# Fourth graph layer: a head's products by source tile, and the values of all sources with their three parts added on TensorE

## The chip, the cores and the metric

The kernel runs on one core of a Trainium2 chip. Its work is spread over five engines that run side by side and meet at semaphores: TensorE (PE: matmuls from SBUF into PSUM; a weight load, PEld, overlaps the matmul before), VectorE (DVE), ScalarE (ACT), GpSimd (POOL, here mostly indirect gathers) and SyncE (SP, plain transfers). Each engine takes its instructions in the order in which they are written. The metric is the device time of one execution in microseconds; the median of three runs of the kernel before is 1979.03 us (1978.99 to 1979.05).

## The reference

Eight graphs of 1024 nodes with 128 features pass four graph layers, each `x = x + layer(relu(layernorm(x)))`. Layer 1 takes a maximum over up to 25 neighbours, layers 2 and 4 are attention with one and with eight heads, layer 3 is dot-product attention. The fourth, cut to what matters (N = 1024, H = 8 heads of HD = 16):

```python
Wh = (h @ W).reshape(b, n, H, HD).transpose(0, 2, 1, 3)
e1 = einsum('bhnd,d->bhn', Wh, a1);  e2 = einsum('bhnd,d->bhn', Wh, a2)
e = e1[:, :, :, None] + e2[:, :, None, :]
e = where(adj == 0, -inf, e)
e = where(e >= 0, e, 0.2 * e)
h_prime = einsum('bhij,bhjd->bhid', softmax(e, axis=-1), Wh)
```

## The kernel before

The exponential of a leaky-ReLU score is a product of a term of the target i and one of the source j, with one pair of terms where e1 + e2 is positive and another where it is not. So the kernel needs no score matrix: for each head it makes a 0/1 matrix "positive and neighbour" (`pos`), and multiplies it with the values of the sources, scaled by their terms. The result for the non-positive side is the sum over all neighbours (a product with the mask alone) less the sum over the positive ones.

The nodes are T = 8 tiles of 128. A value row of a head has W = 17 columns (16 features and the weight itself), in two kinds (positive and other), each as a sum of three bfloat16 parts: 6 x 17 = 102 columns (`vp`). For each head and source tile j:

- ScalarE's `ramps` (line 600) writes `pos[:, head % 2, j, :]`, 1024 targets wide, from a row that TensorE has spread over all partitions (`spread_source`, line 812). `pos` and that row are held for two heads.
- VectorE's `positive` (line 1285) takes the minimum of it with the transposed mask.
- TensorE multiplies it (line 950): 8 target tiles t by 8 source tiles j, 102 columns each, into the two banks `ps_a`, which hold all eight target tiles of one head. The loop over t is outside, and the wait for a source tile (`pos_ready`) stands in the pass of t = 0.
- VectorE's `sum_head` (line 1363) adds the three parts of all eight tiles into `head_out`. TensorE may begin the next head only behind it (`head_ready`).

Beside it, once per head, TensorE makes one target tile of the "all neighbours" sums (line 963): 8 matmuls of 3 x 8 x 17 = 408 columns into `ps_m`, which VectorE's `sum_all` (line 1353) adds up by parts into `all_out`. `combine3` (lines 1374 to 1382) puts both together, GpSimd's `finish` divides and adds them to x.

Graph b's fourth layer also carries graph b+1's first layer: on TensorE, behind the heads, transposes (line 786, heads 0 and 3), the spread of crowded rows (line 775, heads 1 and 4), the linear layer (lines 795 to 797, heads 2 and 5) and the transposes of normalised features (line 807), then the projection (`project`, line 823); on VectorE folds of gathered rows (line 1172), the additions (line 1208) and moments; on ScalarE copies (lines 547 and 565) and the normalisation (line 527). `node_ends` (line 1219), in the middle of `combine3`, starts graph b+1's second layer and needs the projection. In the last graph there is none of this.

VectorE's order in head h is: pos 0 to 5, `sum_head` of head h-1 (SUM_AFTER = 5), pos 6 and 7, `sum_all` of tile h-1, then the steps of the next graph. ScalarE may write the ramps of head h once TensorE has finished head h-2 (`head_done`).

## Time and profile before

| | us |
|---|---|
| median of three runs | 1979.03 |
| the profiled execution | 1979.46 |
| its span, first to last instruction | 1977.7 |
| TensorE busy (matmuls) | 1357.7, 69% of the span |
| VectorE busy | 1440.4, 73% |
| ScalarE busy | 1129.7, 57% |
| GpSimd busy | 1008.1, 51% |

The busy shares are means over stages with different limits, so they tell little of one stage. What ends last is read from the chain of waits and, for the fourth layer, from the timeline of each engine. The third of the eight graphs stands for the middle ones; its fourth layer lies at about 800 to 886 us. The mean granted clock of TensorE over the execution is 0.869 of full; it has two levels, 2.4 GHz (1.00) and 1.2 GHz (0.50).

### The profile page before, as it was taken

To read this page: it belongs to the slowest core of one execution; us is meant where nothing else is said; L and a number is where in the kernel's file an instruction comes from. 1 tells how busy PE (TensorE), PEld (TensorE's weight loads), DVE (VectorE), ACT (ScalarE), POOL (GpSimd) and SP (SyncE) were. 2 spreads that over 40 slices of the span, in tenths; PEclk is the share of its full clock that TensorE was granted. 3 is DMA by queue.
4 is the path that set the end of the run, shared out by engine and by line. 5 is a ranking of instruction groups with operands and counts; after the bars stand their busy time and mean duration, and the time that the engine had idled before them with its cause. 6 is when DMAs were issued, how large, how long until landed. Compare 5 with 4: busy or idle time off the path is not lost.

```text
span 1977.7 us, 33218 instructions
## 1 busy us (share of the span) xinstructions
PE 1357.7 (69%) x11843; PEld 1016.5 (51%) x11843; DVE 1440.4 (73%) x4182; ACT 1129.7 (57%) x1545; POOL 1008.1 (51%) x959
## 2 busy tenths in 40 slices
PE   0002677786869677796769677796769678776875
PEld 0001455565546565565546566466446556555654
DVE  6622587879778787879678787878788875884476
ACT  1100435874569635874569635874569635983685
POOL 2777747626665447626575447626575447300000
PEclk9999788897889788897879788797889789897988
DMA  5434225103251125203251124202251114100000
GB/s 166 122 67 52 46 85 105 41 18 99 51 101 36 41 84 90 58 18 86 62 103 36 41 82 79 68 21 79 67 104 37 28 42 51 26 12 1 1 1 11
DMA packets 73915, 114.50 MB, mean 58 GB/s; under 512 B 16724, under 2 KB 50647, under 8 KB 73687
## 3 DMA queue, kind: packets, MB, share of 16 engines
q0 software_dynamic: 29696, 60.88, 17.9%
q1 hardware_dynamic: 43990, 50.95, 7.8%
q8 instruction: 99, 1.62, 0.3%
q14 instruction: 130, 1.06, 0.2%
HBM read 103.37 MB, written 8.39 MB: 57 GB/s over the span
## 4 chain that ended last, share of the span: by engine, by line
PE 31%; DVE 30%; ACT 18%; issue 12%; POOL 7%; DMA 1%; DVEq 0%; SPq 0%; POOLq 0%; ACTq 0%; another core or an unknown queue 0%
ACT pos L600 8%; POOL gathered L424 6%; PE ps_a L950 5%; PE ps_e L812 5%; PE ps_m L923 4%; DVE best_in L1069 4%; DVE pos L1285 4%; ACT vp_sb L586 3%; DVE gathered L1172 3%; PE ps_e L893 3%; PE ps_m L963 2%; PE ps_a L877 2%; PE ps_a L912 2%; ACT h L527 2%; DVE score L1056 2%
## 5 line engine op out<-in xcount | busy, mean ns | idle before, releaser
L424 POOL DMA_INDIRECT gathered<-feature_table,idx x832 | 875.3, 1052 | 470.8 <-issue 249.5
L600 ACT ACTIVATE pos<-ps_e,big_dst 128x1024 bf16<-128x1024 f32 x552 | 565.5, 1197 | 17.6 <-DVE pos L1293 12.7
L1285 DVE TENSOR_TENSOR pos<-pos,mask_t 128x1024 bf16<-128x1024 bf16 x512 | 329.1, 686 | 29.3 <-ACT pos L600 28.6
L950 PE MATMUL ps_a<-vp_sb,pos 128*128 128x102 bf16 x4096 | 264.1, 227 | 122.4 <-DVE v_sb L1263 50.5
L950 PEld LDWEIGHTS ps_a<-vp_sb,pos 128*128 128x128 bf16 x4096 | 236.2, 108 | 166.9 <-issue 99.7
L877 PE MATMUL ps_a<-vp_sb,pos 128*128 128x129 bf16 x3072 | 209.4, 233 | 63.6 <-DVE pos L1306 44.8
L418 POOL TENSOR_TENSOR all_out<-all_out,recip 128x1024 f32<-128x1024 f32 x8 | 15.5, 1936 | 458.1 <-DVE recip L1382 458.1
L877 PEld LDWEIGHTS ps_a<-vp_sb,pos 128*128 128x128 bf16 x3072 | 193.0, 104 | 81.7 <-DVE pos L1306 60.8
L1172 DVE TENSOR_TENSOR gathered<-gathered 128x128 f32<-128x128 f32 (+2 forms) x256 | 128.0, 520 | 62.0 <-DMA gathered<-feature_table,idx 57.6
L923 PE MATMUL ps_m<-pos 128*128 128x128 f32 x1024 | 139.4, 295 | 11.0 <-DVE xres L1347 11.0
L812 PE MATMUL ps_e<-h_t,src_bc 128*128 128x512 f32 x288 | 141.8, 615 | 0.0
L923 PEld LDWEIGHTS ps_m<-pos 128*128 128x128 f32 x1024 | 133.9, 211 | 12.3 <-issue 12.3
L893 PE MATMUL ps_e<-v_sb 128*128 128x512 f32 x256 | 132.1, 597 | 9.6 <-ACT v_sb L646 9.6
L1332 DVE CUSTOM_DVE_ANT_0 pos<-ps_e,pos 128x1024 f32<-128x1024 f32 x64 | 77.8, 1216 | 79.7 <-ACT pos L657 77.1
L424 POOL DMA_INDIRECT over_rows<-feature_table,over_idx x96 | 97.2, 1013 | 35.9 <-issue 35.9
L631 ACT ACTIVATE o<-ps_a 128x258 f32<-128x258 f32 x64 | 24.6, 384 | 155.6 <-PE ps_a L877 155.6
L912 PE MATMUL ps_a<-ident,pos 128*128 128x128 f32 x512 | 76.9, 299 | 50.5 <-ACT pos L650 50.4
L963 PE MATMUL ps_m<-vp_sb,mask_t 128*128 128x408 bf16 x512 | 107.9, 352 | 0.5 <-DVE vp_sb L1278 0.5
L1069 DVE MAX8 best_in<-score 128x8 f16<-128x128 f16 x512 | 105.3, 279 | 2.2
L657 ACT ACTIVATE pos<-ps_e 128x1024 f32<-128x1024 f32 x64 | 65.2, 1019 | 64.1 <-PE ps_e L894 64.1
L912 PEld LDWEIGHTS ps_a<-ident,pos 128*128 128x128 f32 x512 | 63.1, 152 | 75.4 <-ACT pos L650 69.2
L650 ACT ACTIVATE pos<-pos,neg_max 128x1024 f32<-128x1024 f32 x64 | 73.2, 1144 | 47.2 <-DVE neg_max L1336 47.2
(171 smaller groups left out, 2193.1 us busy)
## 6 DMA issues: line engine op xcount, KB each, us to landing
adj_sb<-in_adj SPq DMA_DIRECT2D x32, 1024.0 KB, 9.5
gathered<-feature_table,idx POOLq DMA_INDIRECT x832, 3.0
xin<-in_x SPq DMA_DIRECT2D x8, 512.0 KB, 5.2
x<-in_x SPq DMA_DIRECT2D x8, 512.0 KB, 3.9
feature_table<-h SPq DMA_DIRECT2D x8, 512.0 KB, 6.6
out_x<-xres SPq DMA_DIRECT2D x8, 512.0 KB
over_rows<-feature_table,over_idx POOLq DMA_INDIRECT x96, 4.9
w_sb<-in_w SPq DMA_DIRECT2D x1, 128.0 KB
```

What stands on the lines that cost most here:

```text
L424: pool.indirect_dma_start(out=out, out_offset=None, in_=tables[parity], in_offset=bass.IndirectOffsetOnAxis(ap=index, axis=0)).then_inc(do ...
L600: act.activation(pos[:, head % 2, j, :], wide_e[head % 2 if g else 1], ACT.Relu, bias=big_dst[:, j, head:head + 1], scale=STEEP).then_inc( ...
L812: last = pe.matmul(o[:, f * 512:f * 512 + 512], lhs, rhs[:, f * 512:f * 512 + 512], start=True, stop=True)
L877: last = pe.matmul(o, pos[:, part, j, rows(t)], vp[0][:, j, 0, k, part * W:part * W + W], start=(n == 0), stop=(n == 3 * T - 1))
L893: pe.matmul(o, q_t[:, rows(t)], k_t[:, c], start=True, stop=False)
L912: last = pe.transpose(tiles_a[:, j, :], e_sb[u % 2][:, rows(j)], ident[:, :])
L923: last = pe.matmul(ps_m[:, 0:C], p_t[u % 2][:, rows(j)], hp[:, j, :], start=(j == 0), stop=(j == T - 1))
L950: last = pe.matmul(tiles_a[:, t, 0:6 * W], pos[:, head % 2, j, rows(t)], vp[1][:, j, head, :, :].rearrange("p k w -> p (k w)"), start=(j = ...
L963: last = pe.matmul(ps_m[:, 0:3 * HEADS * W], mask_t[:, j, rows(head)], vp[1][:, j, :, :, W:2 * W].rearrange("p h k w -> p (h k) w"), start ...
L1069: last = dve.max(best_in[:, t % HALF, 8 * g:8 * g + 8], score[:, width * g:width * g + width])
L1172: return dve.tensor_tensor(out, a, b, ALU.max)
L1285: dve.tensor_tensor(here, here, mask_t[:, j, :], ALU.min).then_inc(pos_ready, 1)
```

## The change

Four things are done.

1. A head's products go by source tile: j is the outer loop, and each source tile is multiplied for all eight target tiles as soon as its `pos` is there. Since eight sums now stay open in two banks, they can't be started by a matmul of their own; `clear` writes zeros to each bank before the head, with a one-row matmul of 512 columns whose weights (`nothing`) are zero.
2. The values of all neighbours are added over source tiles and over the three parts on TensorE (`values_of_all`): 24 matmuls of 136 columns for a target tile, not 8 of 408. In heads 1 to 7 they stand behind source tile 5 (ALL_AFTER); in head 0 behind the spread, as before.
3. Three target tiles share the bank `ps_m`, and VectorE copies them out together (`keep_all`): tiles 0 to 2 in head 3 and 3 to 5 in head 6, behind pos 1 (KEEP_AFTER), 6 and 7 at the end. There is no `sum_all` any more.
4. `sum_head` stands behind pos 2 (SUM_AFTER; pos 3 in head 1), not behind pos 5, and at the end behind the last copy.

```diff
@@ -88,6 +88,7 @@
         pri = sb("pri", [P, N], F16)
         spare = sb("spare", [P, C])
         zero_row = spare[0:1, :]
+        nothing = sb("nothing", [1, P], BF16)
         before = sb("before", [P, P], F16)
         ones_h = sb("ones_h", [P, P], F16)
         identh = sb("identh", [P, P], F16)
@@ -286,7 +287,9 @@
 
 
         AGG_TURN, AGG_COPY, AGG_OVER, AGG_LINEAR = (0, 3), (1, 4), (1, 4), (2, 5)
-        SUM_AFTER = 5
+        SUM_AFTER = 2
+        KEEP_AFTER = 1
+        ALL_AFTER = 5
         NORM_SHIFT = (5, 7)
         PAIR_TOP = (4, 5, 6)
...
@@ -796,6 +800,11 @@
                     pe.matmul(o, agg_t[:, tile], w0_sb[:, 1, :], start=False, stop=False)
                     last = pe.matmul(o, ones[0:1, :], b0_sb[:, :], start=False, stop=True)
                 last.then_inc(linear_done, 1)
+
+            def clear(o):
+
+                pe.matmul(o, nothing[0:1, :], identb[0:1, :].unsqueeze(1).broadcast_to([1, 512 // P, P]),
+                          start=True, stop=False)
 
             def turn(b, layer, f):
                 pe.wait_ge(h_ready, b * 3 * T + T * layer + HALF * (f + 1))
@@ -940,30 +949,37 @@
 
                 pe.wait_ge(v_ready, b * GROUP_COUNT + 3)
                 W = HD + 1
+
+                def values_of_all(t):
+                    at = HEADS * W * (t % 3)
+                    for n in range(3 * T):
+                        j, k = n // 3, n % 3
+                        last = pe.matmul(ps_m[:, at:at + HEADS * W], mask_t[:, j, rows(t)], vp[1][:, j, :, k, W:2 * W],
+                                         start=(n == 0), stop=(n == 3 * T - 1))
+                    last.then_inc(all_done, 1)
+
                 for head in range(HEADS):
                     if head:
                         pe.wait_ge(head_ready, b * HEADS + head)
-                    for t in range(T):
-                        for j in range(T):
-                            if t == 0:
-                                pe.wait_ge(pos_ready, b * T * (1 + HEADS) + T * (1 + head) + j + 1)
+                    for f in range(2):
+                        clear(ps_a[:, f, :])
+                    for j in range(T):
+                        pe.wait_ge(pos_ready, b * T * (1 + HEADS) + T * (1 + head) + j + 1)
+                        for t in range(T):
                             last = pe.matmul(tiles_a[:, t, 0:6 * W], pos[:, head % 2, j, rows(t)],
                                              vp[1][:, j, head, :, :].rearrange("p k w -> p (k w)"),
-                                             start=(j == 0), stop=(j == T - 1))
+                                             start=False, stop=(j == T - 1 and t % HALF == HALF - 1))
+                        if head and j == ALL_AFTER:
+                            if head % 3 == 0:
+                                pe.wait_ge(all_ready, b * 3 + head // 3)
+                            values_of_all(head)
                     last.then_inc(head_done, 1)
                     if head + 2 < HEADS:
                         spread_source(b, 1, head + 2)
-
                     if head == 0:
 
                         pe.wait_ge(parts_done, b * GROUP_COUNT + 3)
-                    else:
-                        pe.wait_ge(all_ready, b * T + head)
-                    for j in range(T):
-                        last = pe.matmul(ps_m[:, 0:3 * HEADS * W], mask_t[:, j, rows(head)],
-                                         vp[1][:, j, :, :, W:2 * W].rearrange("p h k w -> p (h k) w"),
-                                         start=(j == 0), stop=(j == T - 1))
-                    last.then_inc(all_done, 1)
+                        values_of_all(head)
                     if has_next and head in AGG_OVER:
                         spread_over(b + 1, AGG_OVER.index(head))
                     if has_next and head in AGG_LINEAR:
@@ -975,11 +991,11 @@
                         turn(b + 1, 0, 0)
                 if has_next:
                     turn(b + 1, 0, 1)
-                    pe.wait_ge(all_ready, b * T + T)
+                    pe.wait_ge(all_ready, b * 3 + 3)
                     pe.wait_ge(head_ready, b * HEADS + HEADS)
                     project(b + 1, 0)
 
-            pe.wait_ge(consts, 11)
+            pe.wait_ge(consts, 12)
@@ -1347,12 +1363,13 @@
                 dve.scalar_tensor_tensor(out=xres[:, t, :], in0=o2[:, t % 2, :], scalar=0.0, in1=xres[:, t, :],
                                          op0=ALU.max, op1=ALU.add).then_inc(x3_ready, 1)
 
-            def sum_all(b, t):
-                dve.wait_ge(all_done, b * T + t + 1)
-                W = HD + 1
-                dve.tensor_reduce(all_out[:, t, :, :],
-                                          ps_m[:, 0:3 * HEADS * W].rearrange("p (h k w) -> p h w k", h=HEADS, k=3),
-                                          AX.X, ALU.add).then_inc(all_ready, 1)
+            def keep_all(b, g):
+
+                t0, t1 = 3 * g, min(3 * g + 3, T)
+                dve.wait_ge(all_done, b * T + t1)
+                W = HEADS * (HD + 1)
+                dve.tensor_copy(all_out[:, t0:t1, :, :].rearrange("p t h w -> p (t h w)"), ps_m[:, 0:(t1 - t0) * W])\
+                    .then_inc(all_ready, 1)
 
             def sum_head(b, head):
                 if head == 0:
@@ -1367,7 +1384,7 @@
             def combine3(b, has_next):
                 W = HD + 1
                 dve.wait_ge(head_ready, b * HEADS + HEADS)
-                dve.wait_ge(all_ready, b * T + T)
+                dve.wait_ge(all_ready, b * 3 + 3)
                 plus = head_out[:, :, :, 0:W].rearrange("p h t w -> p t h w")
                 minus = head_out[:, :, :, W:2 * W].rearrange("p h t w -> p t h w")
                 a = all_out[:, :, :, :]
@@ -1492,10 +1509,10 @@
                 for head in range(HEADS):
                     for j in range(3 if head == 1 else 0, T if head else 0):
                         positive(b, head, j)
-                        if head and j == SUM_AFTER:
+                        if head in (3, 6) and j == KEEP_AFTER:
+                            keep_all(b, head // 3 - 1)
+                        if head and j == (SUM_AFTER if head > 1 else 3):
                             sum_head(b, head - 1)
-                    if head:
-                        sum_all(b, head - 1)
                     if head == 1:
                         run_sum()
                     if has_next and head - 1 in AGG_OVER:
@@ -1506,8 +1523,8 @@
                         first_moments(b + 1, f, nxt)
                     if has_next and head in NORM_SHIFT:
                         layer_shift(b + 1, 0, NORM_SHIFT.index(head))
+                keep_all(b, 2)
                 sum_head(b, HEADS - 1)
-                sum_all(b, HEADS - 1)
                 combine3(b, has_next)
                 dve.wait_ge(v_att, ch.value)
                 dve.sem_clear(v_att)
...
```

Left out of the diff: GpSimd sets `nothing` to zero at the start, and the waits for constants count one more.

TensorE in the loop's first graph, from the last source tile of head 3 on, before (L950 are the head's products, L812 the spread for head 5, L963 the values of all, L786 the next graph's transposes):

```order
L950 MATMUL ps_a<-vp_sb,pos 128x102 [waits pos_ready]
L950 MATMUL ps_a<-vp_sb,pos 128x102 x56
L812 MATMUL ps_e<-h_t,src_bc 128x512 [waits pos_ready]
L812 MATMUL ps_e<-h_t,src_bc 128x512
L963 MATMUL ps_m<-vp_sb,mask_t 128x408 [waits all_ready]
L963 MATMUL ps_m<-vp_sb,mask_t 128x408 x7
L786 MATMUL ps_n<-ident,agg 128x128 [waits x1_ready,rest_done,agg_ready]
L786 MATMUL ps_n<-ident,agg 128x128 x3
```

The same place in the change, from source tile 5 of head 3 on (L969 products, L957 values of all, L821 spread, L790 transposes):

```order
L969 MATMUL ps_a<-vp_sb,pos 128x102 [waits pos_ready]
L969 MATMUL ps_a<-vp_sb,pos 128x102 x7
L957 MATMUL ps_m<-vp_sb,mask_t 128x136 [waits all_ready]
L957 MATMUL ps_m<-vp_sb,mask_t 128x136 x23
L967 REGISTER_ALU
L969 MATMUL ps_a<-vp_sb,pos 128x102 [waits pos_ready]
L969 MATMUL ps_a<-vp_sb,pos 128x102 x7
...
L821 MATMUL ps_e<-h_t,src_bc 128x512 [waits pos_ready]
L821 MATMUL ps_e<-h_t,src_bc 128x512
L790 MATMUL ps_n<-ident,agg 128x128 [waits x1_ready,rest_done,agg_ready]
L790 MATMUL ps_n<-ident,agg 128x128 x3
```

The 56 products behind the last wait for a source tile are gone from there; 7 follow each wait, and the values, with their wait, have moved from behind the spread to between source tiles 5 and 6.

VectorE in head 3, from pos 5 on, before (L1285 pos, L1363 `sum_head`, L1353 `sum_all`, L1208 the next graph's addition):

```order
L1285 TENSOR_TENSOR pos<-pos,mask_t 128x1024 [waits ramp_ready]
L1363 TENSOR_REDUCE v_sb<-ps_a 128x272 [waits head_done]
L1283 REGISTER_ALU
L1285 TENSOR_TENSOR pos<-pos,mask_t 128x1024 [waits ramp_ready]
...
L1285 TENSOR_TENSOR pos<-pos,mask_t 128x1024 [waits ramp_ready]
L1353 TENSOR_REDUCE all_out<-ps_m 128x136 [waits all_done]
L1208 SCALAR_TENSOR_TENSOR x<-ps_n,x 128x512 [waits residual_loaded,linear_done]
```

In the change, head 3 from pos 1 on (L1301 pos, L1371 `keep_all`, L1380 `sum_head`, L1224 the addition):

```order
L1301 TENSOR_TENSOR pos<-pos,mask_t 128x1024 [waits ramp_ready]
L1371 COPY all_out<-ps_m 128x408 [waits all_done]
L1299 REGISTER_ALU
L1301 TENSOR_TENSOR pos<-pos,mask_t 128x1024 [waits ramp_ready]
L1380 TENSOR_REDUCE v_sb<-ps_a 128x272 [waits head_done]
...
L1301 TENSOR_TENSOR pos<-pos,mask_t 128x1024 [waits ramp_ready]
...
L1224 SCALAR_TENSOR_TENSOR x<-ps_n,x 128x512 [waits residual_loaded,linear_done]
```

The sum of head 2 stands three masked products earlier, the copy of three tiles stands ahead of it, and nothing but masked products is left between it and the addition.

VectorE at the end of the heads, from the last masked product on, before (L1374 and L1376 are the first steps of `combine3`, L1219 is `node_ends`):

```order
L1285 TENSOR_TENSOR pos<-pos,mask_t 128x1024 [waits ramp_ready]
L1353 TENSOR_REDUCE all_out<-ps_m 128x136 [waits all_done]
L1034 REGISTER_ALU
L1035 SCALAR_TENSOR_TENSOR shift<-mv,rstd 128x4 [waits rstd_ready]
L1363 TENSOR_REDUCE v_sb<-ps_a 128x272 [waits head_done]
L1353 TENSOR_REDUCE all_out<-ps_m 128x136 [waits all_done]
L1374 TENSOR_TENSOR all_out<-all_out,v_sb 128x1088 [waits all_ready,head_ready]
L1376 TENSOR_TENSOR all_out<-all_out,beta 128x1088 [waits v_att]
L1219 COPY ends<-ps_a 128x3x2 [waits wh_done]
```

In the change (L1391 and L1393 `combine3`, L1235 `node_ends`):

```order
L1301 TENSOR_TENSOR pos<-pos,mask_t 128x1024 [waits ramp_ready]
L1050 REGISTER_ALU
L1051 SCALAR_TENSOR_TENSOR shift<-mv,rstd 128x4 [waits rstd_ready]
L1371 COPY all_out<-ps_m 128x272 [waits all_done]
L1380 TENSOR_REDUCE v_sb<-ps_a 128x272 [waits head_done]
L1391 TENSOR_TENSOR all_out<-all_out,v_sb 128x1088 [waits all_ready,head_ready]
L1393 TENSOR_TENSOR all_out<-all_out,beta 128x1088 [waits v_att]
L1235 COPY ends<-ps_a 128x3x2 [waits wh_done]
```

A copy of 272 columns stands ahead of the last `sum_head`, and the two `sum_all` are gone.

## Rows read from the trace of the kernel before

**Rows 1.** The page, chain that ended last, shares by engine.

```profile
PE 31%; DVE 30%; ACT 18%; issue 12%; POOL 7%; DMA 1%; DVEq 0%; SPq 0%; POOLq 0%; ACTq 0%; another core or an unknown queue 0%
```

**Rows 2.** Timeline, ScalarE, third graph: start us, length us; in brackets idle before, releaser.

```profile
829.63 16.20 ACT L600 ACTIVATE pos<-ps_e,big_dst 128x1024 bf16<-128x1024 f32 x16 [0.49 <-PE ps_e L812]
849.18 0.60 ACT L547 ACTIVATE agg_t<-ps_n 128x512 f32<-128x512 f32 x1 [3.35 <-PE ps_n L786]
...
877.71 1.65 ACT L527 ACTIVATE h<-x,shift,rstd 128x128 f32<-128x128 f32 x4 [0.89 <-DVE shift L1035]
883.45 0.60 ACT L565 ACTIVATE h_t<-ps_n 128x512 f32<-128x512 f32 x1 [4.09 <-PE ps_n L807]
```

**Rows 3.** Timeline, TensorE, third graph, heads 1 to 7 and the projection behind.

```profile
822.66 5.16 PE L950 MATMUL ps_a<-vp_sb,pos 128*128 128x102 bf16 x64 [2.62 <-DVE v_sb L1363]
...
830.96 1.02 PE L775 MATMUL ps_n<-chosen_t,over_max 128*128 128x512 f32 x2
831.81 3.28 PE L950 MATMUL ps_a<-vp_sb,pos 128*128 128x102 bf16 x64
...
838.24 0.38 PE L795 MATMUL ps_n<-w_sb,h_t 128*128 128x128 f32 x2
...
842.35 3.05 PE L950 MATMUL ps_a<-vp_sb,pos 128*128 128x102 bf16 x64
845.24 1.95 PE L812 MATMUL ps_e<-h_t,src_bc 128*128 128x512 f32 x4
847.03 1.69 PE L963 MATMUL ps_m<-vp_sb,mask_t 128*128 128x408 bf16 x8
848.55 0.60 PE L786 MATMUL ps_n<-ident,agg 128*128 128x128 f32 x4
...
875.99 0.89 PE L950 MATMUL ps_a<-vp_sb,pos 128*128 128x102 bf16 x7 [1.73 <-DVE v_sb L1363]
877.11 4.34 PE L950 MATMUL ps_a<-vp_sb,pos 128*128 128x102 bf16 x57 [0.23 <-DVE pos L1285]
...
884.10 1.61 PE L823 MATMUL ps_a<-wcat,h_t 128*128 128x130 f32 x12 [0.69 <-ACT h_t L565]
```

**Rows 4.** Timeline, VectorE, third graph.

```profile
819.72 1.89 DVE L1285 TENSOR_TENSOR pos<-pos,mask_t 128x1024 bf16<-128x1024 bf16 x3
...
824.14 2.07 DVE L1172 TENSOR_TENSOR gathered<-gathered 128x768 f32<-128x768 f32 x4
...
875.77 1.28 DVE L1285 TENSOR_TENSOR pos<-pos,mask_t 128x1024 bf16<-128x1024 bf16 x2
876.97 0.57 DVE L1353 TENSOR_REDUCE all_out<-ps_m 128x136 f32<-128x408 f32 x1
...
881.50 1.01 DVE L1363 TENSOR_REDUCE v_sb<-ps_a 128x272 f32<-128x816 f32 x1 [3.88 <-PE ps_a L950]
...
883.70 1.29 DVE L1374 TENSOR_TENSOR all_out<-all_out,v_sb 128x1088 f32<-128x1088 f32 x1
...
886.24 0.23 DVE L1219 COPY ends<-ps_a 128x6 f32<-128x6 f32 x2
```

**Rows 5.** Timeline, ScalarE, last graph.

```profile
1903.68 53.45 ACT L600 ACTIVATE pos<-ps_e,big_dst 128x1024 bf16<-128x1024 f32 x53
```

**Rows 6.** Timeline, VectorE, last graph.

```profile
1956.68 1.28 DVE L1285 TENSOR_TENSOR pos<-pos,mask_t 128x1024 bf16<-128x1024 bf16 x2
...
1965.40 1.29 DVE L1374 TENSOR_TENSOR all_out<-all_out,v_sb 128x1088 f32<-128x1088 f32 x1
```

**Rows 7.** TensorE by window: us; busy (instructions); granted clock; DMA share; GB/s.

```profile
811.15:815.97 4.82, 4.82 (x57) 0.50 0.22 38
...
842.35:845.24 2.89, 2.89 (x65) 1.00 0.25 67
```

**Rows 8.** Line 894 alone: duration ns least/median/most, first and last start.

```profile
L894 PE MATMUL ps_e<-nmask,ident_big x128: 379/379/379, 284.8 to 1863.4; 128*128 128x512 bf16 x128
```

**Rows 9.** The page, groups: busy us, mean ns of one | idle before.

```profile
L950 PEld LDWEIGHTS ps_a<-vp_sb,pos 128*128 128x128 bf16 x4096 | 236.2, 108 | 166.9 <-issue 99.7
```

7 lines of the change are left out of this document (4 added, 3 removed).

## The prediction

> **What bounds the kernel now.** I read the chain of waits first. No engine owns it: TensorE has 31% of the span, VectorE 30%, ScalarE 18% [rows 1]. So the fourth layer has to be read stage by stage; I took the third of the eight graphs, whose fourth layer runs from about 800 to 886 us, in the order of time on the three engines. Heads are 0 to 7; a head's ramps (ScalarE, line 600) feed its masked products (VectorE, line 1285, "pos"), these feed 64 TensorE products (line 950), and line 1363 adds those up (sum_head).
>
> ScalarE: 16 ramps in 16.20 us, 1.01 us each or 8.1 us for a head, almost back to back. It waits twice: 0.49 us for the row that TensorE spreads for head 3, 3.35 us before head 5 for TensorE's transposes of the next graph [rows 2]. TensorE: from head 2 to the end (831.81 to 881.45 us) it hardly stops, since it also carries the next graph's first layer [rows 3]. VectorE waits 3.88 us before the last sum_head: the last pos ends at 877.05, and only then can 57 of head 7's 64 products start, because the loop finishes a target tile before it begins the next and the first tile needs all eight source tiles. They take 4.34 us, the sum follows at 881.50, and the next graph's node_ends starts at 886.24 [rows 3, 4]. That is the price of the present order, paid in every graph.
>
> In the last graph nothing of a next graph is in the way. There 53 ramps run without a gap, so ScalarE alone sets the pace, and only the tail from the last pos (ends 1957.96) to the combination (1965.40) can shrink [rows 5, 6].
>
> **The change, part by part.** *Products by source tile.* The 64 products stay, but after a head's last pos only 8 are left. 64 took 2.89 us at full clock, 45 ns each; 57 took 4.82 at half, 85 ns each [rows 7]. So 56 products leave the tail: 2.5 us at full clock, 4.7 at half.
>
> *Clearing.* Two matmuls with 512 columns ahead of each head. At the 0.45 ns a column of the 102-column products that is 0.46 us a pair; from above, the 512-column bfloat16 record of 379 ns [rows 8] gives 0.76. Neither form with one row of weights is in the trace, and no clearing is free, so there is no gain below. I take 0.46: the record has a start-up in it that neighbours hide, as the 102-column products show.
>
> *Values of all.* 24 matmuls of 136 columns replace 8 of 408: 3264 columns either way. The 8 take 1.52 us from their start to the next job [rows 3]; 24 at 0.45 ns a column are 1.47. The upper bound is that every one waits for its own weights: 108 ns a load [rows 9], 2.6 us. I take 1.5, because the 102-column products also load weights each time and pass at 45 ns, so the loads are hidden under still shorter matmuls. The Trainium skill's page "TensorE: Matmul & The Clock Gate" (section "Back-to-back issue gap") states about 81 ns for a load and a matmul of 128 columns; 24 of them would make 1.94 us. The trace's 45 ns for 102 columns speaks against it.
>
> *Adding the parts.* VectorE loses eight sums of 0.57 us [rows 4] and gets three copies, of 408, 408 and 272 columns. At most a copy costs what the sum of the same 408 inputs costs, 0.57, the third two thirds of that or a little more; from below, nothing. I take the upper end, 1.6 us against 4.6. The first two copies lie where VectorE has ramps in stock, the third runs beside head 7's last products: not on the path. One more memset at the start lies beside the first loads: nothing, at most some tenths of a microsecond once.
>
> *sum_head after pos 2 instead of 5.* It frees the bank earlier, but VectorE is strictly in order: if head h-1's products are late, pos 3 to 7 of head h, the copies and the next graph's steps queue behind the wait. I count that below.
>
> *The walk, third graph.* (1) Head 1's pos 3 starts at 819.72 as before [rows 4] and ends at 820.35. sum_head(0) is next, not two pos later, so TensorE begins head 1 at 821.45, not 822.66. (2) VectorE: sum_head 1.0, four pos 2.5, the fold 2.3 (its first four steps 2.07 [rows 4]), three pos 1.9, sum_head(1) 1.0, hence 829.2. TensorE's head 1 (0.46 + 2.9 + 1.5 at full clock) is ready for it at 826.4; at half clock, as the 5.16 us of before [rows 3], not before some 829 us, which would cost 1 to 1.6 us. (3) From 829.2 TensorE has six heads of 4.86 (29.2), four spreads of 1.79 (7.2), two first-layer products of 4.11 (8.2), one spread of the crowded rows (0.85), two transposes (1.2), each from its start to the next start [rows 3]: 46.7. ScalarE and VectorE keep ahead of that. Where sum_head waits for TensorE (by this walk about 1 us in heads 4 and 7) it costs TensorE 0.5, in head 7, where no spread covers it. That gives 876.4. The same jobs without the clearing and the last values add up to 42.5 in the kernel before, yet it took 49.6; 3.6 of the difference are the 1.73 and 0.23 us of idle time and the half clock of the last products [rows 3], the rest short waits for pos. I carry 1.0 of that rest over: 877.4. (4) sum_head 1.0, then 2.54 to node_ends as now (883.70 to 886.24) [rows 4]: 881.1. The other branch, normalising, turning and projecting the next graph's features, ends at about 880.9: pos 7 at 875, 1.65 of normalising, the transposes behind TensorE's 877.4, a 0.60 copy, 2.1 of projection (12 of its 16 matmuls take 1.61) [rows 2, 3]. So node_ends goes from 886.24 to 881.1: 5.1 us less.
>
> Seven graphs at 5.1 are 36. The last one has the tail alone: last pos at 1957.96, 8 products (0.7 at half clock), sum_head 1.0, combination at about 1960 instead of 1965.40; 0.6 off, because the values of head 7, now ahead of the last two source tiles, may run at half clock there: 4.8. Together 40.5. The profiled execution took 1979.46 us (span 1977.7), 0.43 above the median of 1979.03; 1979.5 - 40.5 = **1939**.
>
> **Rivals.** *A, dearer TensorE work.* TensorE becomes the engine that ends last in heads 2 to 7, so each microsecond added per head costs six per graph. If a matmul of 136 columns takes 80 ns (between 61 and 108), values cost 1.95, six heads 2.7 more; the gain is 2.4 a graph, 3.5 in the last: 20, so 1959. At 108 ns it would all be gone (6.7 against 5.1). The 81 ns of the Trainium skill's page named above would be this rival. Against it: 45 ns with a load each. 17%.
>
> *B, slower: the clock.* Products are handed out in eights, with waits between. In the kernel before the clock fell to half where TensorE had stood idle for 1.7 us and more: the 57 products ran at half behind the 1.73 us wait, head 1's 64 began at half behind 2.62 [rows 3]. If heads 6 and 7 run at half in each graph, their 9.7 us of work take 9.7 more; less the 5.1, a graph is 4.6 longer: seven make 32, so 2012. It decides from about 5 us of work per graph at half. The Trainium skill's page "TensorE: Matmul & The Clock Gate" (section "A second HAM failure mode: psum-queue depth-cycling") tells of such a clock that swings because TensorE idles briefly between groups of matmuls. Against it: by the walk TensorE is behind from 829 on and finds its pos ready, so it does not idle between the eights. 7%.
>
> *C, VectorE in order.* If each head's sum_head waits for its products and holds up pos 3 to 7, the gain at the end is paid back ahead of it (0.7 us in each of seven handovers takes the 5.1), and the change does not do what it says: 1976 to 1982, 1979 in the middle. Against it: head h-1's last 8 products come 0.4 us after its last pos, three pos ahead of the sum. 6%.
>
> *D, more.* If the 1.0 carried over and the 0.5 in head 7 are nothing, and ScalarE sets the pace as in the last graph, its waits of 3.84 and about 3.5 of the tail go: 7.3 a graph, 5.5 in the last, 57 together: 1922. 10%.
>
> **How the numbers follow.** Forecast 60%, own range 1926 to 1955 (clearing at 0.76, six per graph, takes 1.8 x 7 = 13 off the gain; head 1 at half clock up to 11 in all; without the carried 1.0 it is 7 better). A 17, D 10, B 7, C 6. The range is 1920 to 1967, from D's middle over most of A; outside are B, C, A's upper end and a part of D, under 2 in 10. A measurement here tells about 0.2%, 4 us, from no change. Faster by more than that: the forecast, A but for a hundredth or so, D, and a hundredth of C: 87%. Within 0.2%: 6%. Slower: 7%.
>
> **What would show it.** Right: in the middle graphs 8, not 57, products between the last pos and the last sum_head; VectorE's 3.88 us wait under 2; the 3.35 us wait of ScalarE about 1.5 to 2; TensorE busy without a gap of over 1 us in heads 2 to 7 at granted clock 1.00; values about 1.5 us a head; node_ends 5 us earlier. Wrong: values of 2 us and more (A), half clock in heads 5 to 7 (B), VectorE waits for head_done in most heads with pos late (C), ScalarE without a wait (D).

## The result, and the profile after the change

| | before | after |
|---|---|---|
| median, us | 1979.01 (1977.28 to 1979.05, 4 runs) | 1953.57 (1950.62 to 1955.38, 4 runs) |
| profiled execution, us; its span | 1979.46; 1977.7 | 1950.62; 1948.7 |
| ratio to before | 1 | 0.9874, 95% interval 0.9861 to 0.9886 |

The change makes the kernel 25.4 us faster, 1.3%. I had forecast 1939, a gain of 40; so the direction and the engine were right and about 15 us of gain are missing.

To see where, I cut each graph in two. The *stretch* runs from the ScalarE row that opens layer four (beta, 128x64) to the VectorE row that opens the next graph's node_ends; the *rest* runs from there to the next graph's layer four. For the third graph these are the two marks, before and after (timelines of ScalarE and VectorE; columns as in the rows ahead: start, length, operation, idle time before and what ended it); the end before is 886.24 [rows 4]:

```profile
800.02 0.24 ACT L574 ACTIVATE beta<-ends 128x64 f32<-128x64 f32 x1
```

```profile
790.90 0.24 ACT L578 ACTIVATE beta<-ends 128x64 f32<-128x64 f32 x1
```

```profile
873.25 0.23 DVE L1235 COPY ends<-ps_a 128x6 f32<-128x6 f32 x2
```

| graph | 1 | 2 | 3 | 4 | 5 | 6 | 7 | 8, to the end |
|---|---|---|---|---|---|---|---|---|
| stretch before | 84.71 | 86.23 | 86.22 | 86.23 | 86.23 | 86.24 | 86.71 | 89.4 |
| stretch after | 82.34 | 82.34 | 82.35 | 82.33 | 82.35 | 82.33 | 82.33 | 86.8 |
| shorter by | 2.37 | 3.89 | 3.87 | 3.90 | 3.88 | 3.91 | 4.38 | 2.6 |
| rest before | 134.92 | 139.10 | 135.73 | 138.99 | 135.70 | 125.38 | 120.83 | |
| rest after | 136.12 | 139.54 | 136.10 | 139.55 | 136.09 | 125.79 | 121.75 | |
| longer by | 1.20 | 0.44 | 0.37 | 0.56 | 0.39 | 0.41 | 0.92 | |

The stretches give 28.8 us, the rests take back 4.3, which leaves 24.5. The two profiled spans differ by 29.0, because the first layer four starts 4.5 us earlier after (350.56 against 355.06). I do not count that part as the change's: nothing that runs up to there was changed but one small memset, and in those experiments below whose code is the same up to there it starts anywhere from 351.0 to 354.6. So the change is worth 24.5 us in the trace, close to the 25.4 of the medians. In the changed kernel the stretches of the seven graphs agree within 0.02 us, which makes the stretch the sharper measure for the experiments.

**TensorE, third graph, after.** The graph starts 9.1 us earlier than in the kernel before, so add 9.1 to compare with [rows 3]:

```profile
812.26 0.60 PE L806 MATMUL ps_a<-identb,nothing 1*128 1x512 bf16 x2 [1.65 <-DVE v_sb L1380]
812.79 3.28 PE L969 MATMUL ps_a<-vp_sb,pos 128*128 128x102 bf16 x48
815.86 2.38 PE L957 MATMUL ps_m<-vp_sb,mask_t 128*128 128x136 bf16 x24
818.09 0.89 PE L969 MATMUL ps_a<-vp_sb,pos 128*128 128x102 bf16 x16
...
821.55 0.60 PE L806 MATMUL ps_a<-identb,nothing 1*128 1x512 bf16 x2
822.08 2.34 PE L969 MATMUL ps_a<-vp_sb,pos 128*128 128x102 bf16 x48
824.26 1.73 PE L957 MATMUL ps_m<-vp_sb,mask_t 128*128 128x136 bf16 x24
825.83 0.88 PE L969 MATMUL ps_a<-vp_sb,pos 128*128 128x102 bf16 x16
...
864.48 0.60 PE L806 MATMUL ps_a<-identb,nothing 1*128 1x512 bf16 x2 [0.65 <-DVE v_sb L1380]
...
868.75 0.88 PE L969 MATMUL ps_a<-vp_sb,pos 128*128 128x102 bf16 x16
869.47 0.61 PE L816 MATMUL ps_n<-ident,h 128*128 128x128 f32 x4
```

Head 2 starts at 821.55. From there to 863.8 TensorE is never idle, it waits 0.65 us ahead of head 7, and the last product ends at about 869.5. A full-clock head is 0.53 (clearing) + 2.18 (48 products) + 1.57 (values) + 0.72 (16 products) = 5.0 us. Head 1, above it, is not a full-clock head: its 48 products take 3.07 us and its values 2.23. The granted clock by window (last three columns: clock, DMA share, GB/s) answers to [rows 7]:

```profile
812.30:813.00 0.70, 0.70 (x7) 0.28 (x8) 0.70 (x2) 0.70 (x2) 0.39 (x2) 1.00 0.00 0
814.00:815.00 1.00, 1.00 (x16) 1.00 (x13) 1.00 (x3) 1.00 (x2) 0.70 (x2) 0.50 0.06 20
816.00:817.00 1.00, 1.00 (x11) 1.00 (x10) 0.93 (x5) 1.00 (x2) 0.92 (x1) 0.50 0.22 62
```

The clock is full (2.4 GHz) when head 1 begins and falls to half (1.2 GHz) about 1.7 us into it. Two idle stretches of 2.22 and 1.65 us stand ahead of head 1; whether they are why it falls is taken up with the experiments.

**VectorE, third graph, after**, to set beside [rows 4]:

```profile
819.01 1.01 DVE L1380 TENSOR_REDUCE v_sb<-ps_a 128x272 f32<-128x816 f32 x1 [0.25 <-PE ps_a L969]
...
826.03 0.58 DVE L1371 COPY all_out<-ps_m 128x408 f32<-128x408 f32 x1 [1.03 <-PE ps_m L957]
...
863.41 1.01 DVE L1380 TENSOR_REDUCE v_sb<-ps_a 128x272 f32<-128x816 f32 x1 [1.20 <-PE ps_a L969]
864.34 3.09 DVE L1301 TENSOR_TENSOR pos<-pos,mask_t 128x1024 bf16<-128x1024 bf16 x5
...
868.95 0.44 DVE L1371 COPY all_out<-ps_m 128x272 f32<-128x272 f32 x1 [1.46 <-PE ps_m L957]
869.67 1.01 DVE L1380 TENSOR_REDUCE v_sb<-ps_a 128x272 f32<-128x816 f32 x1 [0.28 <-PE ps_a L969]
```

The 3.88 us wait ahead of the last sum_head has become 1.46 (for head 7's values, ahead of the copy) and 0.28. What stands between the last masked product (it ends at 867.43) and the last sum_head is not 57 products, but not 8 either: it is nearly all of the 24 matmuls of the values and 16 products, since the values stand between source tiles 5 and 6 and TensorE is behind. VectorE, ahead of TensorE, now also waits 1.03 us (copy) and 1.38 us (the next graph's addition) in head 3, and 1.20 us for the sum_head in heads 4 and 7. **ScalarE** waits 0.78 us before head 3's ramps and 2.79 before head 5's, where it waited 0.49 and 3.35 [rows 2]; its copy of the next graph's turned features, which began at 883.45 behind a wait of 4.09 us, begins at 870.13 now, 4.2 us earlier after the shift:

```profile
820.79 16.18 ACT L604 ACTIVATE pos<-ps_e,big_dst 128x1024 bf16<-128x1024 f32 x16 [0.78 <-PE ps_e L821]
839.76 0.60 ACT L551 ACTIVATE agg_t<-ps_n 128x512 f32<-128x512 f32 x1 [2.79 <-PE ps_n L790]
...
870.13 0.60 ACT L569 ACTIVATE h_t<-ps_n 128x512 f32<-128x512 f32 x1 [0.88 <-PE ps_n L816]
```

**The last graph**, beside [rows 5, 6]. ScalarE's 53 ramps run without a gap as before. VectorE's last masked product ends at 1931.4, and the combination starts at 1936.40:

```profile
1930.69 0.69 DVE L1301 TENSOR_TENSOR pos<-pos,mask_t 128x1024 bf16<-128x1024 bf16 x1 [0.31 <-ACT pos L604]
1934.64 0.44 DVE L1371 COPY all_out<-ps_m 128x272 f32<-128x272 f32 x1 [3.25 <-PE ps_m L957]
1935.36 1.01 DVE L1380 TENSOR_REDUCE v_sb<-ps_a 128x272 f32<-128x816 f32 x1 [0.28 <-PE ps_a L969]
1936.40 1.29 DVE L1391 TENSOR_TENSOR all_out<-all_out,v_sb 128x1088 f32<-128x1088 f32 x1
```

```profile
1927.34 1.03 PE L806 MATMUL ps_a<-identb,nothing 1*128 1x512 bf16 x2 [2.78 <-DVE v_sb L1380]
1928.30 4.26 PE L969 MATMUL ps_a<-vp_sb,pos 128*128 128x102 bf16 x48
1932.36 2.24 PE L957 MATMUL ps_m<-vp_sb,mask_t 128*128 128x136 bf16 x24
1934.44 0.88 PE L969 MATMUL ps_a<-vp_sb,pos 128*128 128x102 bf16 x16
```

TensorE idles 2.78 us ahead of head 7 (there is no head 8 to spread and no next graph to turn). Its clock is at half from 1926.7 to 1933.5: the clearing takes 0.96 and the 48 products 4.06 us, and the values (2.08, about half of them at half clock) lie between the last masked product and the last 16 products, which run at full clock.

### The profile page after: what moved, and what is told of

Its sections match the earlier page's. It is cut to its first block, busy times and chain, and to the rows that moved or that the text cites. A ratio compares the mean times of both kernels' runs of the same rounds, so it can differ in the third digit from the quotient of the medians.

```text
span 1948.7 us, 35437 instructions
## 1 busy us (share of the span) xinstructions
PE 1364.6 (70%) x12963; PEld 1057.9 (54%) x12995; DVE 1423.3 (73%) x4142; ACT 1128.9 (58%) x1545; POOL 1000.2 (51%) x960
## 4 chain that ended last, share of the span: by engine, by line
PE 43%; DVE 24%; ACT 17%; issue 10%; POOL 4%; DMA 0%; SPq 0%; DVEq 0%; POOLq 0%; ACTq 0%; another core or an unknown queue 0%
PE ps_a L969 8%; PE ps_e L821 7%; ACT pos L604 6%; PE ps_m L932 5%; PE ps_m L957 4%; DVE best_in L1085 4%; POOL gathered L428 4%; PE ps_e L902 3%; ACT vp_sb L590 3%; PE ps_a L921 3%; DVE gathered L1188 2%; ACT h L531 2%; PE ps_a L886 2%; PE ps_a L832 2%; DVE score L1072 2%
## 5 line engine op out<-in xcount | busy, mean ns | idle before, releaser
L1301 DVE TENSOR_TENSOR pos<-pos,mask_t 128x1024 bf16<-128x1024 bf16 x512 | 330.2, 688 | 23.3 <-ACT pos L604 22.6
L886 PEld LDWEIGHTS ps_a<-vp_sb,pos 128*128 128x128 bf16 x3072 | 194.6, 104 | 81.5 <-DVE pos L1322 60.6
L969 PEld LDWEIGHTS ps_a<-vp_sb,pos 128*128 128x128 bf16 x4096 | 215.1, 104 | 30.9 <-DVE pos L1301 17.3
L969 PE MATMUL ps_a<-vp_sb,pos 128*128 128x102 bf16 x4096 | 230.3, 220 | 0.0
L821 PE MATMUL ps_e<-h_t,src_bc 128*128 128x512 f32 x288 | 141.4, 614 | 0.0
L957 PE MATMUL ps_m<-vp_sb,mask_t 128*128 128x136 bf16 x1536 | 116.2, 233 | 17.2 <-DVE vp_sb L1294 17.2
L957 PEld LDWEIGHTS ps_m<-vp_sb,mask_t 128*128 128x128 bf16 x1536 | 106.6, 100 | 23.8 <-DVE vp_sb L1294 23.8
L635 ACT ACTIVATE o<-ps_a 128x258 f32<-128x258 f32 x64 | 24.5, 384 | 157.1 <-PE ps_a L886 157.1
```

The lines of the kernel that those rows point to most:

```text
L821: last = pe.matmul(o[:, f * 512:f * 512 + 512], lhs, rhs[:, f * 512:f * 512 + 512], start=True, stop=True)
L886: last = pe.matmul(o, pos[:, part, j, rows(t)], vp[0][:, j, 0, k, part * W:part * W + W], start=(n == 0), stop=(n == 3 * T - 1))
L957: last = pe.matmul(ps_m[:, at:at + HEADS * W], mask_t[:, j, rows(t)], vp[1][:, j, :, k, W:2 * W], start=(n == 0), stop=(n == 3 * T - 1))
L969: last = pe.matmul(tiles_a[:, t, 0:6 * W], pos[:, head % 2, j, rows(t)], vp[1][:, j, head, :, :].rearrange("p k w -> p (k w)"), start=Fals ...
L1301: dve.tensor_tensor(here, here, mask_t[:, j, :], ALU.min).then_inc(pos_ready, 1)
```

## The experiments

The medians are each set against runs of the kernel before on the same chip (1978.1 to 1979.2 us). The stretch is that of the first six graphs or, where the first differs, of the second to the sixth.

| kernel | median, us | ratio to before | stretch, us |
|---|---|---|---|
| before | 1979 | 1 | 86.2 |
| changed kernel | 1953.6 | 0.9874 (0.9861 to 0.9886) | 82.34 |
| products by source tile, values as before | 1951.6 | 0.9862 (0.9846 to 0.9879) | 82.06 |
| values and copies alone | 1979.3 | 1.0007 (0.9997 to 1.0017) | 86.3 |
| early sum_head alone | 1978.2 | 1.0002 (0.9992 to 1.0011) | 86.1 |
| changed, sum_head late again | 1978.2 | 1.0002 (0.9992 to 1.0011) | 85.3 to 86.9 |
| changed, clearing twice | 1974.3 | 0.9978 (0.9968 to 0.9987) | 86.99 |
| changed, no clearing | 1937.7 | 0.9792 (0.9776 to 0.9809) | 79.0 to 80.1 |
| changed, TensorE kept busy ahead of head 1 | 1948.0 | 0.9842 (0.9826 to 0.9859) | 80.83; 82.4 and 84.0 |
| changed, values ahead of each head | 1930.7 | 0.9750 (0.9734 to 0.9766) | 79.57 |
| the same, no clearing | 1937.1 | 0.9793 (0.9776 to 0.9809) | 80.3 to 80.9 |
| the same, no clearing, bias with all rows | 1935.7 | 0.9782 (0.9766 to 0.9799) | 80.5 to 81.2 |
| values ahead, early normalisation | 1926.6 | 0.9742 (0.9726 to 0.9758) | 78.95 |
| the same, bias with all rows | 1929.3 | 0.9754 (0.9736 to 0.9772) | 77.82 or 79.5 to 79.9 |

### Which part of the change is it?

**Products by source tile, values as before.** The clearing, the order of the products and the early sum_head stay; the eight matmuls of 408 columns and VectorE's eight sums come back.

```diff
-                        if head and j == ALL_AFTER:
-                            ...
-                            values_of_all(head)
...
                     if head == 0:
                         pe.wait_ge(parts_done, b * GROUP_COUNT + 3)
-                        values_of_all(head)
+                    else:
+                        pe.wait_ge(all_ready, b * T + head)
+                    values_of_all(head)          # 8 matmuls of 408 columns; VectorE: sum_all(b, head - 1)
```

> The changed kernel with the values of all done as in the kernel before: eight matmuls of 408 columns behind each head's spread, added up by VectorE (eight sums of 0.57 us). Products by source tile, clearing and the early sum_head stay. The changed kernel takes 1953.6 us, the kernel before 1979. Theory P (the gain comes from the order of the products alone; the form of the values and VectorE's lighter adding lie beside other work): 1950 to 1960 us, stretch from the start of layer four to node_ends 82 to 83.2 (82.34 in the changed kernel, 86.2 before). Rival R (VectorE's 3 us less of adding is a good part of the gain): 1965 to 1975, stretch 84 to 85.5.

It ran 1951.6 us with a stretch of 82.06. So theory P holds: the whole gain is in the order of the products (with its clearing) and the early sum. Its tail in the third graph, VectorE's timeline:

```profile
870.64 1.01 DVE L1376 TENSOR_REDUCE v_sb<-ps_a 128x272 f32<-128x816 f32 x1
872.28 0.58 DVE L1366 TENSOR_REDUCE all_out<-ps_m 128x136 f32<-128x408 f32 x1 [0.64 <-PE ps_m L955]
```

The last sum_head does not wait at all here, since no values stand ahead of the last products; the sum of the values follows after a wait of 0.64 us.

**Values and copies alone.** Products by target tile, no clearing, sum_head late.

```diff
-                    for j in range(T):
-                        last = pe.matmul(ps_m[:, 0:3 * HEADS * W], ...)      # 8 of 408 columns
+                    values_of_all(head)                                       # 24 of 136 columns
...
-                    if head:
-                        sum_all(b, head - 1)
+                    if head in (3, 6):
+                        keep_all(b, head // 3 - 1)
```

> The kernel before with the values of all as in the changed kernel (24 matmuls of 136 columns behind a head's products, three copies by VectorE), but products by target tile, no clearing, and sum_head after the sixth masked product as before. Theory P (VectorE's adding was beside other work, the 3.88 us wait ahead of the last sum_head stays): 1976 to 1980 us, stretch 85.8 to 86.4. Rival R (the lighter VectorE shortens every head): 1962 to 1972, stretch 84 to 85.5. If 24 matmuls were dearer than 8, above 1980.

1979.3 us: nothing, as theory P has it. VectorE adds 3 us less and gains nothing by it; at the last sum_head it waits longer than before (VectorE, third graph):

```profile
881.38 1.01 DVE L1377 TENSOR_REDUCE v_sb<-ps_a 128x272 f32<-128x816 f32 x1 [4.37 <-PE ps_a L968]
```

4.37 us here, 3.88 before [rows 4].

**The early sum_head alone**, in the kernel before:

```diff
-                        if head and j == SUM_AFTER:
+                        if head and j == (2 if head > 1 else 3):
                             sum_head(b, head - 1)
```

> The kernel before with nothing changed but the place of sum_head: head h-1's sum after the third masked product of head h (the fourth for head 1) instead of the sixth. Products by target tile, no clearing, values and their sums as before. Theory T (the early sum and the order by source tile only pay together: after the last masked product 57 products still wait, 2.3 to 3.9 us of VectorE's wait): stretch from the start of layer four to node_ends 84 to 86 (86.2 before, 82.3 in the changed kernel), 1964 to 1978 us. Rival U (the early sum alone is the gain): stretch under 83, 1950 to 1957 us.

1978.2 us, ratio 1.0002. Theory U falls, and T's 1964 to 1978 was still too hopeful. TensorE begins head 1 earlier, 21.4 us behind the start of layer four instead of 22.6, but then meets masked products that are not there yet, and the last wait is the old one to the hundredth (VectorE, third graph):

```profile
880.13 1.01 DVE L1363 TENSOR_REDUCE v_sb<-ps_a 128x272 f32<-128x816 f32 x1 [3.88 <-PE ps_a L950]
```

**The changed kernel with sum_head late again.**

```diff
-        SUM_AFTER = 2
+        SUM_AFTER = 5
...
-                        if head and j == (SUM_AFTER if head > 1 else 3):
+                        if head and j == SUM_AFTER:
```

> The changed kernel with sum_head(h-1) after the sixth masked product of head h, as in the kernel before, instead of after the third or fourth. Theory P (TensorE paces heads 2 to 7 and gets its bank later: head 1 starts 1.2 us later, and each of the following heads whose products TensorE has finished early waits for two or three masked products more): stretch 84 to 86, 1965 to 1980 us. Rival S (the early sum matters for nothing, the order of the products is all): stretch 82.2 to 82.8, 1952 to 1957.

1978.2 us, ratio 1.0002, stretch 85.3 in three of the first six graphs and 86.9 in the other three, in which the clock falls to half inside head 3: over the whole execution the gain is gone. TensorE now waits for its bank again, 2.85 us ahead of head 1 and 1.1 to 1.2 ahead of heads 5 and 7 (first line), and the first copy, which stands ahead of the late sum in VectorE's order, waits 2.38 us for values that TensorE reaches only then (second line; third graph):

```profile
824.45 0.60 PE L806 MATMUL ps_a<-identb,nothing 1*128 1x512 bf16 x2 [2.85 <-DVE v_sb L1380]
```

```profile
838.27 0.58 DVE L1371 COPY all_out<-ps_m 128x408 f32<-128x408 f32 x1 [2.38 <-PE ps_m L957]
```

So neither half, as built here, does anything by itself (early sum alone 1.0002, order and values without it 1.0002), and together they make 26 us. By target tile, a bank that is free early is of no use, since the first tile needs all eight masked products. By source tile, products that could start early wait for the bank: in the third graph head 1 starts 1.2 us later than in the changed kernel, head 5 another 1.2, head 7 another 0.5, and node_ends 3.0. This kernel also pays for clearing and keeps the copies where they are in the change; the order by source tile with the late sum and without these two was not run, so whether it would gain something there is open.

### Does TensorE pace heads 2 to 7?

**Clearing twice.**

```diff
                     for f in range(2):
+                        clear(ps_a[:, f, :], True)      # the same matmul, closed by a stop flag
                         clear(ps_a[:, f, :])
```

> The changed kernel with every clearing matmul issued twice (a pair more per head). The changed kernel takes 1953.6 us; a clearing pair takes 0.53 us there at full clock. Theory P (TensorE alone paces heads 2 to 7 of the first seven graphs, every microsecond of work in them counts): six heads x 0.53 = 3.2 us a graph, 22 in seven graphs, about 1 in the last graph's head 7: 1976 us; the stretch from the start of layer four to node_ends goes from 82.34 to 85.5 us. Rival Q (VectorE's order or ScalarE's ramps set the pace, TensorE has slack): at most 5 us more, 1954 to 1959, stretch under 83.

1974.3 us, 20.7 above the changed kernel. In the first six graphs the stretch is 4.65 longer, not 3.2. The 1.45 more is the clock: TensorE had no idle time in the 22 us ahead, and yet the clock falls and head 3's 48 products take 3.8 us instead of 2.2 (timeline, and the clock by window, third graph):

```profile
840.98 1.02 PE L806 MATMUL ps_a<-identb,nothing 1*128 1x512 bf16 x4
841.93 3.94 PE L970 MATMUL ps_a<-vp_sb,pos 128*128 128x102 bf16 x48
```

```profile
841.00:842.00 1.00, 1.00 (x8) 0.33 (x6) 0.79 (x2) 1.00 (x2) 0.91 (x1) 1.00 0.24 66
843.00:844.00 1.00, 1.00 (x15) 1.00 (x13) 1.00 (x5) 1.00 (x2) 0.69 (x2) 0.50 0.20 53
```

The rests are 1.1 to 1.4 us shorter in the first five graphs, and the last graph is 2.4 us shorter, since its head 7 runs at full clock here; so the time came out a little under the forecast all the same. Theory P stands: work added to TensorE in heads 2 to 7 counts in full. Q falls.

**No clearing.** The first product in each bank carries the start flag. The Trainium skill's page "PSUM — Partial Sum Buffer" (section "The four PSUM rules") says how that can do: the flag clears a mark on each word of the bank and leaves the data beside its own output as they are, and a later product without the flag overwrites a word whose mark is clear. No row of the trace shows this by itself.

```diff
-                    for f in range(2):
-                        clear(ps_a[:, f, :])
...
-                                             start=False, stop=(...))
+                                             start=(j == 0 and t % HALF == 0), stop=(...))
```

> The changed kernel without the clearing matmuls; the first product in each of the two banks carries the start flag instead, the output stays the same. Theory P (TensorE paces heads 2 to 7): 6 x 0.53 = 3.2 us less a graph, of which ScalarE's waits (3.6 us a graph) leave room for nearly all: 2.5 to 3.2 a graph, 18 to 22 in seven graphs, and about 1 in the last (its clearing at half clock): 1931 to 1935 us, stretch from the start of layer four to node_ends 79.1 to 79.8. Rival Q (TensorE has slack): within 4 us of 1953.6, stretch above 81.5.

1937.7 us, some us short of theory P's 1931 to 1935. In the first two graphs the stretch is 78.96, 3.4 us less. That looks like the 3.2 us of clearing, but it is not: 1.5 of it is the clock. In this kernel head 1 runs at full clock in all seven graphs, with 2.67 and 1.73 us of idle time ahead of it in the third (48 products in 2.2 us to the start of the values, not 3.07; timeline, and the clock by window):

```profile
808.95 2.36 PE L967 MATMUL ps_a<-vp_sb,pos 128*128 128x102 bf16 x48 [1.73 <-DVE v_sb L1378]
```

```profile
809.00:811.00 2.00, 2.00 (x45) 2.00 (x46) 2.00 (x4) 2.00 (x3) 1.52 (x2) 1.00 0.14 33
```

The clearing itself gave 1.9 of its 3.2 us; then TensorE waits, 1.11 us for its bank ahead of head 7 and for masked products inside it. So in the changed kernel ScalarE and VectorE are only about 2 us a graph behind TensorE. In the next four graphs the stretch is 80.0; there the clock fell to half behind head 7 and the next graph's projection paid for it (third graph; its 12 products took 1.61 us in [rows 3], here 2.21, and node_ends waits for them):

```profile
864.39 2.21 PE L832 MATMUL ps_a<-wcat,h_t 128*128 128x130 f32 x12 [0.69 <-ACT h_t L569]
```

```profile
867.50 0.24 DVE L1233 COPY ends<-ps_a 128x6 f32<-128x6 f32 x2 [1.82 <-PE ps_m L832]
```

### Is it the clock that delays head 2?

**TensorE kept busy ahead of head 1**, by products of no use:

```diff
+                def nothing_new(n):
+                    for i in range(n):
+                        pe.matmul(ps_m[:, 408:510], mask_t[:, i % T, 0:P], identb[:, 0:102], start=True, stop=True)
...
+                        nothing_new(36)          # ahead of the wait for parts_done, head 0
...
+                        nothing_new(32)          # behind head 0's turn of the next graph
```

> The changed kernel with products of no use (36 and 32 matmuls of 102 columns into columns of ps_m that nobody reads) in TensorE's two idle stretches ahead of head 1 (2.2 and 1.65 us). Theory K (these idle stretches are why the granted clock falls to half inside head 1, and that is why head 2 starts 1.45 us later than predicted): clock 1.00 through head 1, its 48 products 2.2 instead of 3.07 us, its values 1.6 instead of 2.23, head 2 starts 1.5 us earlier and node_ends with it: stretch 80.8 to 81.0 instead of 82.34, seven graphs 10 us: 1943 us. Rival L (head 2's start is set by VectorE, which folds and sums in order, whatever TensorE's clock): stretch 82.0 to 82.4, 1951 to 1954. Rival M (the clock falls all the same): head 1 as before, 1953.6 or some us above.

Four of the first six graphs have a stretch of 80.83 to 80.84, 1.5 less than 82.34, as theory K has it: head 1 runs at full clock (third graph; 2.2 us for 48 products to the start of the values), and head 2 starts 1.5 us earlier in its graph:

```profile
813.51 2.36 PE L973 MATMUL ps_a<-vp_sb,pos 128*128 128x102 bf16 x48
815.71 1.73 PE L961 MATMUL ps_m<-vp_sb,mask_t 128*128 128x136 bf16 x24
```

In the first and the sixth graph head 1 runs at full clock too, but the clock falls later, in head 3 and in the sixth also in head 6, with no idle time in the 19 us before, and the stretch is 82.4 and 84.0. So 5.6 us of the 10 came out. L falls: VectorE did not hold head 2. That head 1's clock is what delays head 2 is shown. That the two idle stretches are why it falls is not: without clearing the same stretches, 2.67 and 1.73 us long, stood ahead of head 1 and the clock did not fall.

**Values ahead of each head.** Head h's values are computed before TensorE waits for its bank, and the copies stand behind the last masked product of heads 2, 5 and 7.

```diff
                     if head:
+                        if head % 3 == 0:
+                            pe.wait_ge(all_ready, b * 3 + head // 3)
+                        values_of_all(head)
                         pe.wait_ge(head_ready, b * HEADS + head)
...
-                        if head in (3, 6) and j == KEEP_AFTER:
-                            keep_all(b, head // 3 - 1)
...
+                    if head in (2, 5, 7):
+                        keep_all(b, head // 3)
```

> The changed kernel with the values of tile h ahead of head h's clearing, before TensorE waits for the bank, and the three copies behind the last masked product of heads 2, 5 and 7. Theory P with the tail of the last graph set by head 7's values (2.1 us at half clock after the last masked product): the 0.65 us wait ahead of head 7 is filled in seven graphs (4.5 us), the last graph ends 2 to 3 us earlier: 1946 to 1948 us, stretch 81.7 instead of 82.34. Rival Q (VectorE in order paces): the copies and the sums wait as before, 1951 to 1955, stretch 82.2 or more.

1930.7 us: 16 us better than my own theory P. I had counted the wait ahead of head 7 and the last graph's tail, and overlooked head 1. There the values fill the 1.65 us of idle time, and the clock stays full through head 1, so head 1 is done 3.1 us earlier in its graph (24.8 us behind the start of layer four, 27.9 in the changed kernel), half by the work moved into the wait and half by the clock. Third graph:

```profile
807.97 1.73 PE L957 MATMUL ps_m<-vp_sb,mask_t 128*128 128x136 bf16 x24
809.79 0.60 PE L806 MATMUL ps_a<-identb,nothing 1*128 1x512 bf16 x2
810.32 3.09 PE L972 MATMUL ps_a<-vp_sb,pos 128*128 128x102 bf16 x64
```

The stretch is 79.57 in the first six graphs, 2.77 less. In the seventh it is 82.58, no gain: TensorE idles 1.34 us ahead of head 2, and the clock is at half in that head. The last graph is 3.3 us shorter. The tail's other branch ends last now: node_ends waits 0.53 us for the projection of the next graph's features:

```profile
868.00 0.24 DVE L1234 COPY ends<-ps_a 128x6 f32<-128x6 f32 x2 [0.53 <-PE ps_m L832]
```

### Towards a faster kernel

**Values ahead and no clearing**, the two edits above together.

> The changed kernel without the clearing matmuls (start flag on the first product of each bank) and with the values of tile h ahead of head h, copies behind heads 2, 5 and 7. The values ahead of the heads alone measured 1930.7 us (stretch 79.57), the missing clearing alone 1937.7 (stretch 78.96 to 80). Theory P+K (with TensorE's work cut, ScalarE's ramps pace; its last waits of 0.75 us go, and what is left is the tail: normalising, turning and projecting the next graph): stretch 78.3 to 79.2, 1921 to 1928 us. Rival N (TensorE then waits in the last heads and the clock falls to half in head 7, as it did without clearing): stretch 79.6 to 80.5, 1930 to 1937.

1937.1 us, no better than without clearing alone and 6 us worse than with the values ahead alone. Rival N has the time, at its edge, but puts the fall in the wrong place. With 3 us less to do, TensorE waits 0.45 and 0.47 us for masked products in head 7, is done with the head at full clock, and then waits 1.70 us for the next graph's normalised features (0.80 with clearing). In that wait, or up to 0.2 us behind it, the clock falls in each of the seven graphs. The 12 products of the projection take 2.97 us instead of 1.61 [rows 3], and node_ends waits 3.67 us for them (third graph):

```profile
862.80 1.11 PE L816 MATMUL ps_n<-ident,h 128*128 128x128 f32 x4 [1.70 <-ACT h L531]
864.60 2.97 PE L832 MATMUL ps_a<-wcat,h_t 128*128 128x130 f32 x12 [0.69 <-ACT h_t L569]
```

```profile
868.47 0.23 DVE L1232 COPY ends<-ps_a 128x6 f32<-128x6 f32 x2 [3.67 <-PE ps_m L832]
```

**The bias with all rows**, in that kernel: I suspected the first layer's products, because one in three of them uses one row of weights, and behind them the clock had fallen without any idle time (clearing twice, TensorE kept busy).

```diff
-                    last = pe.matmul(o, ones[0:1, :], b0_sb[:, :], start=False, stop=True)
+                    last = pe.matmul(o, share[:, :], b0_sb[:, :], start=False, stop=True)   # 1/128, 128 equal rows
```

> The kernel without clearing and with the values ahead of each head (1937.1 us, stretch 80.3 to 80.9, clock at half in head 7 of every graph although TensorE had not been idle for 9 us before it fell), with the first layer's bias added by a product with all 128 rows (128 equal rows of the bias times 1/128) instead of one row. The output stays the same. Theory X (products with one row of weights leave most of the array unused, and that is why the clock falls behind the first layer's products): clock 1.00 in head 7, its projection 1.4 instead of 2.75 us, stretch 78.3 to 78.8, 1922 to 1926 us. Rival Y (it falls for another reason, the stretches of waiting for masked products in head 7 or the float32 products as such): 1934 to 1939 us, clock as before.

1935.7 us; the clock falls behind head 7 as before. This does not test theory X, for two reasons. The expectation's premise, no idle time for 9 us ahead of the fall, is wrong: in the kernel it starts from, the fall lies in or right behind the 1.70 us wait just shown. And the product with all rows is also much cheaper, so TensorE got a new wait of 2.09 us ahead of head 7 (second line):

```profile
846.41 0.39 PE L803 MATMUL ps_n<-b_sb,share 128*128 128x128 f32 x2
...
857.38 2.56 PE L972 MATMUL ps_a<-vp_sb,pos 128*128 128x102 bf16 x48 [2.09 <-DVE v_sb L1379]
```

**Values ahead, and an earlier normalisation**, with clearing, against the 0.53 us:

```diff
+                    if has_next and head == HEADS - 1:
+                        ramps(b, 1, head, range(0, 5))
+                        layer_deviation(b + 1, 0, 1)
+                        ramps(b, 1, head, range(5, T))
...
+                        if has_next and head == HEADS - 1 and j == 6:
+                            layer_shift(b + 1, 0, 1)
```

> The kernel with the values ahead of each head (1930.7 us, stretch 79.57), in which also the second half of the next graph's first normalisation gets its deviation after five of head 7's ramps instead of behind all, and its shift behind the seventh masked product. There the projection, at the end of that normalisation, kept node_ends waiting 0.53 us. Theory V: that wait goes, stretch 79.0, 0.5 us in seven graphs: 1926 to 1928 us. Rival W (the 0.5 us of ScalarE's work put between the ramps delays head 7's last ramps by as much, or the clock falls elsewhere): stretch 79.4 to 80, 1930 to 1934 us.

1926.6 us, stretch 78.95 in six graphs (80.53 in the seventh): theory V, and the fastest kernel of this study, 2.6% faster than before. The last sum_head still waits 1.11 us for TensorE, and node_ends for nothing.

**The same with all rows in the bias** (and, in the last graph alone, 40 products of no use ahead of head 7's values).

> The kernel with the values ahead of each head and the early normalisation (1926.6 us, stretch 78.95, clearing kept), with two additions: the first layer's bias by a product with all 128 rows, which takes two times 1.35 us a graph off TensorE (2.68 instead of 4.03 us for a half), and in the last graph alone 40 products of no use ahead of head 7's values, where TensorE idled 1.8 us. The output stays the same. Theory P (TensorE still ends last in head 7 by 1.1 us, so its lighter work counts until ScalarE's ramps pace): stretch 78.0 to 78.5, 1920 to 1924 us. Rival N (with less work TensorE waits in head 7 and the clock falls to half there, as in the two kernels without clearing): stretch 79.5 to 81, 1930 to 1938 us.

1929.3 us: both theories, by turns. In graphs 3 and 5 the clock stays full and the stretch is 77.82, the shortest seen; in graphs 1, 2, 4 and 6 it falls to half behind head 7, after waits of 0.3 to 0.8 us, and the stretch is 79.5 to 79.9. Together that is no gain. The 40 products of no use changed nothing either: the last graph takes 83.58 us, 83.50 without them.

## Why the prediction was right, and where it was not

**Right: the bound, the mechanism and most of the sizes.** TensorE paces heads 2 to 7: doubling the clearing lengthened the stretch by all of its TensorE time and a fall of the clock, and leaving it out shortened the heads until, after about 2 us, TensorE waited for others. The 56 products no longer wait for the last masked product; the sign that I had named, 8 products behind it, did not come (16 and the values), though the walk itself had TensorE 2.4 us behind there and it was 2.2. Values cost 1.57 us at full clock against my 1.5, 65 ns each and not the 81 of the Trainium skill's page "TensorE: Matmul & The Clock Gate" (section "Back-to-back issue gap") that I had set beside rival A; that rival is out. The lighter adding is worth nothing, as the walk had it: two kernels show it. Step 1 of the walk had head 1 at 821.45, and it came at 821.37 in the old count. Step 3, from head 2's start to the last product, was 46.7 + 0.5 + 1.0 = 48.2 us; the trace has 47.92. Inside it the parts shifted: the clearing 0.53 instead of 0.46, a head 5.0 instead of 4.86, the crowded spread 0.96 instead of 0.85, with smaller ones the other way 0.6 for the graph; the 1.0 that I had carried for short waits was not waits but mostly this. Step 4 was 3.7 us and came out at 3.8. The waits of about 1 us for the sum in heads 4 and 7 are there (1.20), and the one in head 7 costs TensorE 0.65 where I had 0.5. VectorE's last wait went under 2 us as announced; ScalarE's before head 5 is 2.79 and not 1.5 to 2, which fits head 2's late start, the next point.

**Wrong: step 2 of the walk.** I let head 2 start at 829.2, with head 1 at full clock. It started at 830.66 in the old count, because the clock fell inside head 1. I had written that case down, with its price of 1 to 1.6 us, and did not take it, although the nearest row spoke for it: in the kernel before, head 1's 64 products took 5.16 us, 3.4 of them at half clock, behind such a wait [rows 3]. (They did not begin at half, as I wrote: the clock fell 0.5 us into them.) The run with TensorE kept busy shows that the clock in head 1 is the cause, 1.5 us a graph, and the run without clearing, at full clock there, agrees. With step 3 a little shorter than forecast, a middle graph is 1.2 us short of the 5.1. One more thing in step 2 was luck: I took 829.2 from VectorE's order, but TensorE runs into head 2 without a gap, from head 1 over two spreads. With head 1 at full clock that way happens to take just as long: with TensorE kept busy head 2 starts at 829.15 in the old count.

**Wrong: "paid in every graph".** I read one graph and multiplied by seven. In the first graph the wait ahead of the last sum_head was not 3.88 but 2.27 us, because the 57 products ran there at full clock (VectorE, kernel before):

```profile
435.02 1.01 DVE L1363 TENSOR_REDUCE v_sb<-ps_a 128x272 f32<-128x816 f32 x1 [2.27 <-PE ps_a L950]
```

So there was less to win there: 2.37 instead of 5.1. The graphs' shortfalls against 5.1 add up to 9.5 us: 1.2 in each of five, 2.7 in the first, 0.7 in the seventh.

**Wrong: the last graph.** Of 4.8 us 2.6 came. I had put 0.6 on the values of head 7 running at half clock. In fact the clearing and the 48 products run at half too, so the values begin 1.0 us after the last masked product and take 2.1, and the last 16 products, at full clock, take 0.9: 4.0 us from the last masked product to sum_head where I had 0.7 and a margin of 0.6.

**Not in the prediction at all: the rests**, 4.3 us. Their code is unchanged. In the first place where the third graph's rest falls back by 0.2 us, the eight products that follow the turn of the third layer's features took 5.59 us before and 5.81 after, and the clock's half stretches lie at other moments there. Over the kernels run here, a rest between the same two graphs differs by 1.6 to 2.7 us. That it is the clock throughout is not shown.

40.5 forecast, less 9.5, 2.2 and 4.3, is the 24.5 of the trace.

**The rivals.** Rival B (half clock in heads 6 and 7) did not come in the first seven graphs of the changed kernel; a half clock behind head 7 is what held back both kernels without clearing. Rival C is there as waits of 1.0 to 1.4 us on VectorE in heads 3, 4 and 7; only the one in head 7 costs TensorE time (0.65 us). With the sum put back to its late place the whole gain goes, by a way that I had not priced: VectorE in order and TensorE's bank hold each other up.

## What to carry to other kernels

Two edits that each remove one of two conditions for the same start (here the operand's order and the free bank) can be worth nothing apart and everything together, as they were here; measure them as a pair before throwing either away. Put work that depends on nothing into an engine's waits, not into its stream: moved ahead of each head, the values gave 23 us on top of the change, at head 1 half of it by the clock. And where an engine's clock follows its work, taking work off it can make it slower: try each saving with the clock's rows beside it, in every repetition, not in one. A saving that is as large as one expects can still have come from elsewhere: without clearing nearly half of it was head 1's clock.

## What the runs showed of the hardware that I had not expected

- The clock can fall with no idle time ahead. With the clearing doubled TensorE had worked for 22 us without a gap when the granted clock went from 1.00 to 0.50 (2.4 to 1.2 GHz) and stayed there for about 3 us, at the same place in each of the first six graphs: behind the next graph's first-layer products of the first half (float32, one pair in three with one row of weights) and the clearing. Three other runs have such a fall behind the same products (TensorE kept busy, products by source tile with the values as before, the late sum), each in some graphs only, and the changed kernel has the same products without one. Whether the one-row products are the reason stays open; the run with all rows did not test it. The Trainium skill's page "TensorE: Matmul & The Clock Gate" (section "HAM oscillation — how this bites in real kernels") names gaps in which TensorE idles as what brings the clock down; in these rows there is none.
- Nor does the same idle time always bring a fall. Behind 2.22 and 1.65 us of it the clock fell inside head 1 of the changed kernel, behind 2.67 and 1.73 us in the kernel without clearing it stayed at 1.00 through that head. In the last graph it was at half in head 7 behind 2.78 us (changed kernel) and full behind 2.35 (clearing twice).
- A product with one row of weights in a float32 stream with 128 rows is dearer than one with all 128. A pair of the bias products takes 0.41 us to the next start, and 0.22 with all rows; a half of the first layer goes from 4.03 to 2.68 us, since the pairs beside them also pass faster (0.22 us instead of mostly 0.31 to 0.33).
- A clearing pair (one row, 512 columns twice) takes 0.53 us at full clock and 0.96 at half, nearly the factor of the 102-column products with all rows (45 and 85 ns).
